# Attention with a running ring of maxima: one score of each block moves ahead of the weighted sum, and staging waits on other events

**Trace summary.** The page is one execution under the profiler, slowest core; times in us unless marked ns, Lnnn a source line. Parts: engine busy times, 40 slices in busy tenths (PEclk is TensorE's granted clock), DMA queues, the critical chain, the costliest instruction groups (busy, mean ns, idle before and its releaser), DMA issues.

```text
span 926.4 us, 21350 instructions
## 1 busy us (share of the span) xinstructions
PE 810.4 (87%) x6444; PEld 329.4 (36%) x6444; DVE 808.4 (87%) x1472; ACT 593.4 (64%) x756; POOL 320.5 (35%) x543
## 2 busy tenths in 40 slices
PE   2789999898988898998888888889888888898886
PEld 1345566424323333333333333333333333333333
DVE  6998888787999999999999999999999999999932
ACT  4434433223777777777777777677777777777774
POOL 2235543321333333333333333333333333333331
PEclk9999999997999999999999999999999999999999
DMA  5244322201111111111111111111111111111002
GB/s 155 69 128 132 92 69 68 69 0 37 38 38 38 38 38 36 36 37 36 36 45 42 50 45 36 36 36 36 36 36 36 37 37 36 36 45 53 12 25 68
DMA packets 43558, 45.80 MB, mean 49 GB/s; under 512 B 7516, under 2 KB 32860, under 8 KB 43528
## 3 DMA queue, kind: packets, MB, share of 16 engines
q1 hardware_dynamic: 43528, 45.43, 17.2%
HBM read 30.33 MB, written 14.68 MB: 49 GB/s over the span
## 4 chain that ended last, share of the span: by engine, by line
PE 29%; DVE 22%; issue 11%; ACT 5%; SPq 4%; DMA 4%; DVEq 1%; POOL 0%; ACTq 0%; POOLq 0%
DVE negmax L416 21%; PE psum L1116 14%; PE psum L381 9%; ACT probs L1212 5%; DMA k_stage<-in_k_rows 4%; PE psum L1089 3%; SPq L360 1%; SPq L363 1%; PE psum L1151 1%; PE psum L1126 1%; SPq L362 1%; PE psum L457 1%; DVEq L415 1%; SPq L357 1%; SPq L367 1%
## 5 line engine op out<-in xcount | busy, mean ns | idle before, releaser
L416 DVE TENSOR_REDUCE negmax<-psum 128x1 f32<-128x512 f32 x976 | 610.8, 684 | 42.1 <-PE psum L381 37.9
L1212 ACT ACTIVATE probs<-psum 128x1024 f32<-128x1024 f32 x512 | 496.1, 1021 | 186.3 <-PE psum L1089 185.1
L381 PE MATMUL psum<-k_stage,q_stage 63*128 63x128 bf16 (+7 forms) x1792 | 354.4, 290 | 47.2 <-DMA k_stage<-in_k_rows 10.5
L1053 POOL TENSOR_TENSOR probs<-probs,factor 128x256 f32<-128x256 f32 x256 | 186.8, 730 | 459.1 <-ACT probs L1212 459.1
L1116 PE MATMUL psum<-probs,v_stage 128*32 128x512 f32 x2048 | 273.7, 606 | 2.2 <-POOL probs L1053 2.1
L381 PEld LDWEIGHTS psum<-k_stage,q_stage 63*128 63x128 bf16 (+1 forms) x1792 | 128.0, 94 | 360.1 <-DVE negmax L416 289.0
L1089 PE MATMUL psum<-q_stage,k_stage 63*128 63x128 bf16 (+7 forms) x1792 | 211.0, 287 | 1.3 <-DMA q_stage<-m_rows 0.9
L1089 PEld LDWEIGHTS psum<-q_stage,k_stage 63*128 63x128 bf16 (+1 forms) x1792 | 94.8, 95 | 37.7 <-ACT probs L1212 10.2
L588 POOL TENSOR_TENSOR hid<-relu 128x512 f32<-128x512 f32 x32 | 42.8, 1353 | 96.7 <-ACT relu L748 96.5
L744 ACT ACTIVATE relu<-psum,bcol 128x512 f32<-128x512 f32 x32 | 21.9, 686 | 82.3 <-PE psum L667 82.3
L1116 PEld LDWEIGHTS psum<-probs,v_stage 128*32 128x32 f32 x2048 | 40.6, 108 | 53.9 <-issue 45.2
(11 more groups left out here) (96 smaller groups left out, 455.8 us busy)
## 6 DMA issues: line engine op xcount, KB each, us to landing
k_stage<-k_parts SPq DMA_DIRECT2D x64, 192.0 KB
q_parts<-parts SPq DMA_DIRECT2D x48, 128.0 KB, 2.3
k_parts<-parts SPq DMA_DIRECT2D x48, 128.0 KB, 2.3
q_stage<-q_parts SPq DMA_DIRECT2D x64, 96.0 KB
factor<-in_factors SPq DMA_DIRECT2D x32, 128.0 KB
k_stage<-in_k_rows SPq DMA_DIRECT2D x64, 48.0 KB
acc<-in_x SPq DMA_DIRECT2D x4, 512.0 KB, 5.7
out<-acc SPq DMA_DIRECT2D x8, 256.0 KB, 2.3
```

The costliest lines, as they stand in the source:

```text
L381: ins = nc.tensor.matmul(psum[:, bank, s0 - h * 512:s1 - h * 512], q_stage[a * HB:a * HB + rows, slot, j * P:(j + 1) * P], k_stage[a * HB: ...
L416: nc.vector.tensor_reduce(negmax[:, slot_of(v), j, a, h:h + 1], psum[:, bank, :], AX_X, ALU.max, negate=True).then_inc(half_used, 1)
L1053: nc.gpsimd.tensor_tensor(tile, tile, factor[:, slot], ALU.mult).then_inc(d_ready, 1)
L1212: nc.scalar.activation(probs[:, n % PROBS], psum[:, bank:bank + 2, :], ACT.Exp).then_inc(e_ready, 1)
```

**Starting point.**

| | before |
|---|---|
| median of 3 runs | 930.33 us (928.65 to 932.87) |
| profiled execution: time / span | 928.4 us / 926.4 us |
| TensorE matmul busy | 810.4 us (87%) |
| VectorE busy | 808.4 us (87%) |
| ScalarE busy | 593.4 us (64%) |
| GpSimd busy | 320.5 us (35%) |
| reductions L416 | 976, 610.8 us busy |
| mean granted TensorE clock | 0.986 |

**Reference program.**

```python
xn = _layernorm(x)                                   # x: (4, 1024, 128)
qkv = xn @ W_qkv + b_qkv                             # 16 heads of 8
scores = einsum('bhtd,bhsd->bhts', q, k) * scale + bias[None]   # bias: slope * min(s - t, 0)
w = softmax(scores, axis=-1)
y = einsum('bhts,bhsd->bhtd', w, v)                  # then y @ W_proj + b_proj
# a second branch: 8 experts over xn, gated by their softmax, relu(xn @ wi + lora) @ wo
out = x + attention(xn) + experts(xn)
```

**Modification.** Score 0 of a block now comes first in TensorE's order, ahead of the first ring half and the weighted sum; a turn comes behind the second ring half, and score 1 behind the turn. ScalarE's copies of what was turned move in the same way, and the order of the bank pairs with them. Staging of queries and keys waits for the last scores of the unit that had the slot, in place of its weighted sums; the factor is staged last, behind a wait for the diagonal products, with a semaphore of its own that GpSimd waits for. GpSimd's diagonal product waits for both exponentials of the block, and TensorE's weighted sum waits for the diagonal product alone.

```diff
--- before.py
+++ after.py
@@ -57,7 +57,7 @@
 LAG = 2
 VP = 32
 MAX_LINKS = 5
-LOADS = 9
+LOADS = 8
 HALVES = 2 * NT * 2
 EPS = 1e-5
 SCALE = 1.0 / float(np.sqrt(D))
@@ -317,6 +317,9 @@
 
     fixed = sem("fixed_rows_staged")
     staged = [sem(f"unit_staged{r}") for r in range(RING)]
+    factor_staged = [sem(f"factor_staged{r}") for r in range(RING)]
+    s_ready = sem("scores_in_psum")
+    d_ready = sem("diagonal_done")
     half_ready = sem("max_scores_in_psum")
     half_used = sem("half_maxima")
     m_ready = sem("maxima_ready")
@@ -353,9 +356,7 @@
     def stage(sp, t, v):
         u, slot = number(t, v), slot_of(v)
 
-        wait(sp, pv_done, (u - RING + 1) * NT)
-        sp.dma_start(factor[:, slot],
-                     factors[bass.ds(u % PAIRS, 1)].rearrange("o p a t -> (o p) a t")).then_inc(staged[slot], 16)
+        wait(sp, s_ready, (u - RING + 1) * (2 * NT))
         for a in range(2):
             sp.dma_start(q_stage[products(a), slot],
                          q_parts[bass.ds(u, 1), a].rearrange("o c d t -> (o c d) t")).then_inc(staged[slot], 16)
@@ -367,6 +368,10 @@
             sp.dma_start(
                 k_stage[bias(a), slot],
                 k_bias[bass.ds(u % PAIRS, 1), a].rearrange("o r f t -> (o r) f t")).then_inc(staged[slot], 16)
+        wait(sp, d_ready, (u - RING + 1) * NT)
+        sp.dma_start(
+            factor[:, slot],
+            factors[bass.ds(u % PAIRS, 1)].rearrange("o p a t -> (o p) a t")).then_inc(factor_staged[slot], 16)
 
     def staged_wait(pe, t, v):
 
@@ -472,6 +477,7 @@
     steps.ring_half, steps.ring_wait, steps.join_halves = ring_half, ring_wait, join_halves
     steps.half_ready, steps.negmax, steps.m_chain = half_ready, negmax, m_chain
     steps.v_zero = v_zero
+    steps.s_ready, steps.d_ready, steps.factor_staged = s_ready, d_ready, factor_staged
     steps.part_maxima, steps.half_used = part_maxima, half_used
     steps.turn_maxima, steps.copy_maxima = turn_maxima, copy_maxima
     steps.m_staged, steps.v_staged, steps.mt_copied = m_staged, v_staged, mt_copied
@@ -938,9 +944,8 @@
         y_turned = tmp("y_turned", [P, 4, CT, RING * YW])
         y_inv = tmp("y_inv", [P, 4 * CT, RING])
         turned = tmp("turned", [P, 2, CHUNK])
-        s_ready = sem("scores_in_psum")
+        s_ready, d_ready = steps.s_ready, steps.d_ready
         e_ready = sem("exponentials")
-        d_ready = sem("diagonal_done")
         m_staged, v_staged, mt_copied = steps.m_staged, steps.v_staged, steps.mt_copied
         half_used = steps.half_used
         pv_done, yt_copied = steps.pv_done, steps.yt_copied
@@ -994,11 +999,12 @@
 
             row = []
             for i in range(NT):
-                row += [("s", i, 0), ("s", i, 1)]
+                turns = []
                 if i == Y_STEP and begins(v) and v:
-                    row.append(("y", 0, 0))
+                    turns.append(("y", 0, 0))
                 if i == MAX_STEP and v + 1 < UNITS:
-                    row.append(("m", 0, 0))
+                    turns.append(("m", 0, 0))
+                row += [("s", i, 0)] + turns + [("s", i, 1)]
             return row
 
         def pair_of(v, item):
@@ -1048,7 +1054,9 @@
                     for i in range(NT):
                         c = i // CT
 
-                        wait(pool, e_ready, u * TILE_STEPS + 2 * i + c + 1)
+                        if i == 0:
+                            pool.wait_ge(steps.factor_staged[slot], fill(t, v) * 16)
+                        pool.wait_ge(e_ready, u * TILE_STEPS + 2 * i + 2)
                         tile = probs[:, (2 * i + c) % PROBS, :, (i % CT) * P:(i % CT + 1) * P]
                         nc.gpsimd.tensor_tensor(tile, tile, factor[:, slot], ALU.mult).then_inc(d_ready, 1)
                         if i == 1 and not beyond(t, v + 2):
@@ -1108,7 +1116,6 @@
                         pe.wait_ge(v_staged, u + 1)
                         if begins(v):
                             wait(pe, y_copied, earlier(t, v) + 1)
-                    pe.wait_ge(e_ready, u * TILE_STEPS + 2 * i + 2)
                     pe.wait_ge(d_ready, u * NT + i + 1)
                     for a in range(2):
                         for c in range(2):
@@ -1158,22 +1165,22 @@
                 def body(t, v):
                     start = isinstance(t, int) and v == 0
                     for i in range(NT):
+                        scores(t, v, i, 0)
                         ring_halves(t, v, i, 0)
                         if i >= LAG:
                             weigh(t, v, i - LAG)
                         elif not start:
                             weigh(t, v - 1, NT + i - LAG)
                         ring_halves(t, v, i, 1)
-                        scores(t, v, i, 0)
-                        ring_halves(t, v, i, 2)
-                        scores(t, v, i, 1)
-                        ring_halves(t, v, i, 3)
                         if i == Y_STEP and begins(v) and v:
                             wait_pair(t, v, ("y", 0, 0))
                             turn_y(earlier(t, v), pair_of(v, ("y", 0, 0)))
                         if i == MAX_STEP and not beyond(t, v + 1):
                             wait_pair(t, v, ("m", 0, 0))
                             steps.turn_maxima(pe, t, v + 1, pair_of(v, ("m", 0, 0)))
+                        scores(t, v, i, 1)
+                        ring_halves(t, v, i, 2)
+                        ring_halves(t, v, i, 3)
                         if final(t, v):
                             if 1 <= i <= EARLY:
                                 project(i - 1)
@@ -1205,6 +1212,10 @@
                     u = number(t, v)
                     for i in range(NT):
                         for c in range(2):
+                            if c == 1 and i == Y_STEP and begins(v) and v:
+                                copy_yt(earlier(t, v), pair_of(v, ("y", 0, 0)))
+                            if c == 1 and i == MAX_STEP and not beyond(t, v + 1):
+                                steps.copy_maxima(act, t, v + 1, pair_of(v, ("m", 0, 0)))
                             n = 2 * i + c
                             bank = pair_of(v, ("s", i, c))
                             act.wait_ge(s_ready, u * TILE_STEPS + n + 1)
@@ -1215,10 +1226,6 @@
                             copy_y(earlier(t, v), u)
                         if i == CT and begins(v - 1) and v > 1:
                             act.wait_ge(y_done, 2 * (earlier(t, v) + 1))
-                        if i == Y_STEP and begins(v) and v:
-                            copy_yt(earlier(t, v), pair_of(v, ("y", 0, 0)))
-                        if i == MAX_STEP and not beyond(t, v + 1):
-                            steps.copy_maxima(act, t, v + 1, pair_of(v, ("m", 0, 0)))
                 units(body, act)
                 copy_y(LAST_GROUP, UNITS)
                 copy_yt(LAST_GROUP, LAST_BANK)
```

**After the run.** Faster: a run takes 2.7% less time than it did.

The changed kernel takes 905.21 us (median of 4 runs, 903.41 to 909.29); the kernel before, with a further run, takes 930.72 us. The ratio is 0.9732 (95% interval 0.969 to 0.9774): 25.5 us less. The granted clock was 0.99 from 220 to 860 us in the traces of both kernels, and 0.96 before and 0.94 after ahead of 217 us.

A forecast was written before the change was run, and what follows sets the result against it. VectorE's reductions, 2.49 us a block, were taken as the floor. About 33 us of its idle time goes, 9 and 3 us come back, net about 22 us: 908 us, range 896 to 922.

The forecast's parts named there:

- The main cause: TensorE at the turn of the maxima: its wait for an exponential goes; 0.83 us idle, block 3.35 us instead of 2.49.
- The earlier staging: Staging of a unit: released by last scores, it starts some 4 us earlier, beyond the longest wait of 1.2 us.
- What comes back: Next unit's first score in TensorE's order: new waiting for its maxima, 0.3 us a unit, 9 us.
- The third unit: ScalarE's copy of the sums, ahead of an exponential wanted earlier: perhaps 0.3 us more every third unit, 3 us.
- the floor: VectorE in attention: four half-row reductions cost 2.49 us a block whatever TensorE does, about 20 us a unit, unchanged.
- 33 us out: VectorE's idle time ahead of reductions, about 1.1 us a unit: about 33 us over some 31 units goes.
- 12 us back: New waiting in attention: 9 us for first scores' maxima and 3 us for the copy of the sums.
- The way to slower: First score's wait for maxima empties the ring over 1.3 us in each unit, giving about 940 us; slower 0.05.

**Why the forecast of 908 us held, and which of its steps did not.**

**The main cause.** The new order removes the stall that each unit had at the turn of the maxima. Before, TensorE turned them behind two scores issued together and sat idle until the first of these scores' exponential had left its banks, 24.2 us in 31 turns; that emptied the ring of three banks from which VectorE takes its row maxima. After, the turns wait for nothing. With the new order alone, and the staging of before, the kernel took 915.7 us against 931.4 us: 15.7 of the 25.5 us. The forecast had this mechanism, and its size for one turn's block (3.35 us against 2.49); that block now takes 2.69 us.

**What makes it work is the pair of moves.** With the turns alone put between the scores, and both scores behind the weighted sum, the kernel took 928.2 us: the second score waits 1.03 us in the turn's place. With the scores alone split around the sum, and the turns behind, it took 945.8 us: the next block's first score waits, and the maxima leave later. With both moves, two ring halves and a weighted sum of 1.06 us stand between the two scores, with the turn, and cover the exponential of 1.02 us. The forecast said that the turn, once ahead of the second score, waits only for an exponential of the block before, long done. That is true of the turn; the forecast did not ask whether the score behind it could wait in its stead.

**The earlier staging.** The forecast had TensorE's wait for the staged keys (k_stage) go, since staging now starts with the last scores of an older unit and not with its last sum, and it went: none is left from 400 to 800 us, where 12.7 us stood. With the new staging alone, in the old order, the kernel took 922.4 us, 9.0 us less than before.

**What comes back.** Estimated was 0.3 us a unit of the first score waiting for its maxima; the trace after shows 5.9 us over 19 units, 0.31 us. In the chain that ended last the transfer takes 1.93 us to land, in the order turn, copy, issue, landing, first score, ring half, sum. The Trainium skill, "DMA: Bandwidth & Descriptors", section "Anatomy of one DMA — SWDGE (gpsimd) path", gives a fixed cost of about 2.0 us for a DMA on GpSimd's path, whatever its size. The landing here, on the queue of SyncE, lies near it. The wait can't be had back by putting that one score later: with the first score of each unit behind the sum again, the kernel took 926.6 us, since then that block's two exponentials run together and the next block waits 0.76 us.

**The third unit.** The forecast gave 0.3 us in every third unit, 3 us in all, for the copy of the sums, which stands in ScalarE's order ahead of an exponential that is now wanted earlier. The mechanism came, and the term was too small: in the unit that starts near 600 us, ScalarE waits 0.96 us for the last weighted sum and copies for 0.60 us, and the first score two blocks on waits 0.83 us for an exponential behind that copy (7 times in 400 us, 8.9 us with the others from 230 to 900 us). A gain that the forecast did not name makes up for most of it: before, the turn of y waited 0.75 us for an exponential, as the turn of the maxima did (6 times in 400 us, 7.5 us from 250 to 920 us), and now it follows the sum and a ring half without that wait.

**The step that failed is the floor.** The forecast said that a block costs VectorE 2.49 us whatever TensorE does. For VectorE's own rate it took a row of 15 reductions in 9.35 us. In it stands a wait of about 0.1 us a block (2.49 less four times 0.599) that is not listed as idle time, because successive reductions overlap in the records (0.68 us each, 0.60 us apart when nothing holds them). With the weighted sum cut to 384 of 512 columns, so 0.85 us in place of 1.06, and nothing taken off the reductions, a block took 2.39 us, reductions stood 0.599 us apart, and the kernel took 877.9 us. So a block is a ring: a ring half waits for a reduction to free its bank, the sum stands behind it in TensorE's order, the second ring half behind the sum, and its reduction releases the next block. The starts of single records from 250 to 850 us show both waits, so neither engine ran at its own rate. In the changed kernel 156 of 229 ring halves ahead of a sum start 0.06 us after the reduction that frees their bank, and 181 of 229 reductions of the half behind the sum start 0.04 us after that half is done; in the kernel before it was 165 and 203 of 221, and with the shorter sum only 30 of 233 reductions still started so. The change left that ring alone, so the wrong floor did no harm: it was the period both before and after. It would have misled anyone who asked what to do next.

**The sum.** 33 us out, 12 us back and 22 net were forecast (the terms give 21), 25.5 measured. The parts measured are 15.7 us for the order, with all that it gives back, and 9.0 us for the staging. That the total came so close is in part luck. The 33 us were VectorE's listed idle time, and of that 18.0 us went (42.1 to 24.1), less than the 23.3 us by which the 31 units became shorter: listed idle time counts from the end of a record, and the record of a reduction outlasts the spacing by 0.08 us, so it understates each wait. The copy of the sums cost about three times its term, and the turn of y gave most of that back unforeseen.

**The way to slower** was that the first score's wait for the maxima empties the ring for over 1.3 us a unit. It is 0.31 us here, because the turn moved forward with the score. With the scores split and the turns left behind both it is 0.62 us (11.7 us over 19 units); that kernel came out slower, 945.8 us, though 17.8 us of waiting for exponentials weigh more in it.

**What to carry to other kernels.**

Where an in-order engine reuses buffers that another engine drains, ask of each item in its order not only what it waits for, but what the item behind it will wait for once the stall has been moved; put the longest independent piece (here a sum of 1.06 us) between two items that share a drain of 1.02 us. Before an engine's rate is called a floor, compare its spacing in the steady stretch with the spacing of a few instructions that surely had no wait (1.89 us for three, so 0.60 apart, against 0.62): a ring of waits through two engines leaves both looking nearly full.

**What the runs showed that was not expected.**

TensorE's matmul busy time rose from 810.4 to 826.9 us while it did the same 6444 matmuls in a shorter span: the scores from 211.0 to 259.1 us, the ring halves from 354.4 to 324.2 us. How overlapping records are shared out between them was not followed up. The Trainium skill, "Trainium Kernel Development and Optimization", section "Performance Expectations", calls matmul busy time a bad metric for how close a kernel is to roofline, because matmuls are pipelined. This trace agrees that it does not measure the work done: it rose with the same matmuls, while the weight loads stand still (329.4 and 329.3 us).

A gap of some 0.1 us in every block weighs about as much as the whole change: a sum shorter by 0.21 us (a quarter of its columns left out) brought 27 us (905.2 to 877.9), part of it from smaller stalls. The Trainium skill, "Perfetto Trace Analysis", section "Optimization Strategy", says that the same gap repeating on an engine that should be saturated can mean too few buffers. Three banks for the ring fit that reading, as most ring halves ahead of a sum start 0.06 us after a reduction frees their bank, but a fourth bank was not tried.
